# Scatter-adds of the source sums spread over three tables in DRAM, and x1 read from SBUF in the bilinear stage

## The edit

There are three tables instead of two. The table of the j-th scatter-add of group n is (j + n mod 2) mod 3, and each waits for the one before it on its own table. The count of landed scatter-adds that others wait for is worked out anew. The third table is cleared in the softmax stage like the two others, which is 44 more transfers of 144 KB. The bilinear stage loads three tables, so as many loads as before, since x1 is no longer loaded: DVE and GpSimd read it from `x1s`. PE transposes and adds three tables, with three matmuls of 128 x 128 for two, in each of 98 packs. Node stage 0 stores nothing.

```diff
-TABLES = 2
+TABLES = 3
@@ which scatter-adds have landed, and their table
         def landed(k, i, c):
-            return i * GJ + (GJ * c + TABLES - 1 - k) // TABLES
+            even = len(range(k, GJ, TABLES))
+            both_groups = even + len(range((k - 1) % TABLES, GJ, TABLES))
+            return (i + c // 2) * both_groups + c % 2 * even
+        def table_of(n, j):
+            return (j + n % 2) % TABLES
+        def x1_of(i, c):
+            return x1s[:, bass.ds((2 * i + c) * W, W)]
@@ loads and stores of the node stages
-        node_loads = [..., [(xin, x1_t), (ain, sums[0]), (rin, sums[1])], ...]
+        node_loads = [..., [(xin, sums[0]), (ain, sums[1]), (rin, sums[2])], ...]
-        node_store = [x1_t, x2_t, h_t, x3_t, out]
+        node_store = [None, x2_t, h_t, x3_t, out]
@@ GpSimd
                     for j in range(GJ):
-                        t = n * GJ + j
-                        if t >= TABLES:
-                            pool.wait_ge(added[t % TABLES], 16 * (t // TABLES))
-                        pool.indirect_dma_start(sums[t % TABLES],
+                        k = table_of(n, j)
+                        if sent[k]:
+                            pool.wait_ge(added[k], 16 * sent[k])
+                        sent[k] += 1
+                        pool.indirect_dma_start(sums[k],
...
-                        multiply(pool, pool_prod[k - 1], raw[k - 1], xin[c][:, :], g, k).then_inc(b_pool, 1)
+                        multiply(pool, pool_prod[k - 1], raw[k - 1], x1_of(i, c), g, k).then_inc(b_pool, 1)
@@ PE, turn
-                pe.matmul(ps[0][...], ain[c % 2][:, g * P:(g + 1) * P], ident, start=True, stop=False)
-                pe.matmul(ps[0][...], rin[c % 2][:, g * P:(g + 1) * P], ident, start=False, stop=True).then_inc(b_tps, 1)
+                for table in (xin, ain, rin):
+                    last = pe.matmul(ps[0][...], table[c % 2][:, g * P:(g + 1) * P], ident,
+                                     start=table is xin, stop=table is rin)
+                last.then_inc(b_tps, 1)
@@ DVE, bilinear stage
-                multiply(dve, prod[n_par(c, g)], bank_of(0), xin[c % 2][:, :], g, 0).then_inc(b_read[0], 1)
+                multiply(dve, prod[n_par(c, g)], bank_of(0), x1_of(i, c), g, 0).then_inc(b_read[0], 1)
-                dve.tensor_tensor(vv[:, :], zz, xin[c][:, :], ALU.add).then_inc(v_done, 1)
+                dve.tensor_tensor(vv[:, :], zz, x1_of(i, c), ALU.add).then_inc(v_done, 1)
```

More of the change, by code:

```diff
@@ L112, in dram @@
             return nc.dram_tensor(name, shape, dt).ap()
-        x1_t, x2_t, h_t, x3_t = (dram(n, [NP, F]) for n in ("x1_t", "x2_t", "h_t", "x3_t"))
+        x2_t, h_t, x3_t = (dram(n, [NP, F]) for n in ("x2_t", "h_t", "x3_t"))
         ft_t = dram("ft_t", [NP + EP, F])
@@ L273, in build_program @@
         ft_scattered = pair("ft_scattered")
-        sum_in, rel_in, added = pair("sum_in"), pair("rel_in"), pair("added")
+        sum_in, rel_in, added = pair("sum_in"), pair("rel_in"), [sem(f"added{k}") for k in range(TABLES)]
         y_zero, blk_done, turned_done, expand_ps, masked_done, red_done, y_done_all = (
@@ L389, in build_program @@
         NODE_PHASES = 5
-        node_loads = [[(xin, x), (ain, ft_t)], [(xin, x1_t), (ain, sums[0]), (rin, sums[1])], [(xin, x2_t), (ain, None)],
+        node_loads = [[(xin, x), (ain, ft_t)], [(xin, sums[0]), (ain, sums[1]), (rin, sums[2])], [(xin, x2_t), (ain, None)],
                       [(xin, h_t), (ain, None)], [(rin, x3_t), (ain, None)]]
         late_loads = {3: (rin, x2_t), 4: (xin, x3_t)}
-        node_store = [x1_t, x2_t, h_t, x3_t, out]
+        node_store = [None, x2_t, h_t, x3_t, out]
         loads_before = [sum(len(n) for n in node_loads[:k]) * NODE_HALF for k in range(NODE_PHASES + 1)]
@@ L516, in step @@
                     wait(y_done, node_count(ph, i, c) + 1)
-                    made = yout[c][:, :] if ph else x1s[:, bass.ds((2 * i + c) * W, W)]
-                    sp.dma_start(rows(node_store[ph], i, c), tiled(made)).then_inc(stored[c], 16)
+                    if ph:
+                        sp.dma_start(rows(node_store[ph], i, c), tiled(yout[c][:, :])).then_inc(stored[c], 16)
                     if inside(i, c + 2, NODE_TILES):
@@ L531, in node_stage @@
                 for c in range(2):
-                    wait(stored[c], 16 * NODE_HALF * (ph + 1))
+                    if ph:
+                        wait(stored[c], 16 * NODE_HALF * ph)
             def sum_by_source(key_t, key_row):
@@ L579, in _ @@
             for k in range(TABLES):
-                wait(added[k], 16 * GJ * GROUPS // TABLES)
+                wait(added[k], 16 * landed(k, 0, GROUPS))
             node_stage(1)
@@ L631, in sum_by_source @@
                 pool.wait_ge(sums_zero, 16 * CLEARS * TABLES)
+                sent = [0] * TABLES
                 for n in range(GROUPS):
@@ L635, in sum_by_source @@
                     for j in range(GJ):
-                        t = n * GJ + j
-                        if t >= TABLES:
-                            pool.wait_ge(added[t % TABLES], 16 * (t // TABLES))
-                        pool.indirect_dma_start(sums[t % TABLES],
+                        k = table_of(n, j)
[3 more added lines that the diff above has]
+                        pool.indirect_dma_start(sums[k],
                                                 bass.IndirectOffsetOnAxis(ap=sidx[n % 2][:, j:j + 1], axis=0),
-                                                cmb[n % 2][:, j, :], None, compute_op=ALU.add
-                                                ).then_inc(added[t % TABLES], 16)
+                                                cmb[n % 2][:, j, :], None, compute_op=ALU.add).then_inc(added[k], 16)
             def sum_by_destination(k, table):
                 for b in range(2):
-                    pool.wait_ge(stored[b], 16 * NODE_HALF * (k + 2))
+                    pool.wait_ge(stored[b], 16 * NODE_HALF * (k + 1))
                 if k == 0:
@@ L659, in bilinear @@
             def bilinear(i, c):
-                wait_loaded(pool, 1, i, c)
                 for g in range(PACKS):
@@ L1099, in turn @@
                     pe.wait_ge(b_tsb, n - 1)
[L1100 to L1103, removed]
+                for table in (xin, ain, rin):
+                    last = pe.matmul(ps[0][:, 512 * par_:512 * par_ + P], table[c % 2][:, g * P:(g + 1) * P], ident,
+                                     start=table is xin, stop=table is rin)
+                last.then_inc(b_tps, 1)
             def bilinear(i, c):
@@ L1357, in wait_yout @@
             def wait_yout(ph, i, c):
-                if ph or later(i, c, 2):
-                    dve.wait_ge(stored[c], i * 16 + 16 * NODE_HALF * ph)
+                if ph > 1 or later(i, c, 2):
+                    dve.wait_ge(stored[c], i * 16 + 16 * NODE_HALF * (ph - 1))
             def norm(ph, n_norm, i, c, v, between=()):
@@ L1570, in first_pair @@
                 n = pack_count(i, c, g)
-                if g == 0:
-                    wait_loaded(dve, 1, i, c)
                 dve.wait_ge(b_ps, 4 * n + 1)
```

## What the kernel has to compute

```python
# 100000 nodes, 16 features, 50000 edges; four layers, each followed by a layer norm
x = _layernorm(x + _L0(x, edge_attr_16, ..., src, dst))     # edge softmax; gives x1
x = _layernorm(x + _L1(x, [src, dst], W_tp, weight, bias))  # bilinear: the change acts here; gives x2
x = _layernorm(x + _L2(x, [src, dst], ...))                 # two GIN convolutions
x = _layernorm(x + _L3(x, src, dst, edge_type_8, ...))      # GRU

def _L1(x, (row, col), W_tp, weight, bias):
    messages = einsum('eu,ev,uvw->ew', x[row], x[col], W_tp)
    out = zeros_like(x).at[row].add(messages)
    return out @ weight.T + bias
```

## The kernel as it stood

| what | before |
|---|---|
| time, median of three | 5447.12 us |
| profiled execution: time, span | 5444.44 us, 5442.6 us |
| busy over the span: PE, DVE, ACT, POOL | 3274.5, 3795.1, 1641.6, 3080.9 us |
| 2000 to 2200 us (scatter-adds): PE, DVE, POOL busy, of 200 us | 77.70, 91.36, 146.01 us |
| 2600 to 2800 us (bilinear stage): PE, DVE, POOL busy, of 200 us | 160.03, 198.76, 114.80 us |
| 2600 to 2800 us: granted clock of PE; 2000 to 2200 us | 0.91; 0.55 |
| instructions that wait for scatter-adds besides POOL's own: DVE L1458, ACT L770 | 352.0, 221.3 us |

### Profiler output for the unedited kernel

The page is one execution under the profiler, slowest core; times in us unless marked ns, Lnnn a source line. Parts: engine busy times, 40 slices in busy tenths (PEclk is TensorE's granted clock), DMA queues, the critical chain, the costliest instruction groups (busy, mean ns, idle before and its releaser), DMA issues.

```text
span 5442.6 us, 56112 instructions
## 1 busy us (share of the span) xinstructions
PE 3274.5 (60%) x12161; PEld 2405.8 (44%) x12161; DVE 3795.1 (70%) x6342; ACT 1641.6 (30%) x4066; POOL 3080.9 (57%) x2659
## 2 busy tenths in 40 slices
PE   5888888888614333333787534454444444876586
PEld 2444444444414333333666434443344324776432
DVE  5999999999776444443999845654556675555588
ACT  2555555555432111111333201111111341222143
POOL 2677776777603777776555577734777106777000
PEclk9999999999995555556998755667566565567698
DMA  3111111111152333332111100022000230000122
GB/s 92 31 38 38 37 35 35 38 38 35 33 149 52 52 52 52 52 44 34 48 47 42 33 7 7 7 71 77 7 7 7 84 99 12 7 7 7 31 84 74
DMA packets 407366, 231.38 MB, mean 43 GB/s; under 512 B 127146, under 2 KB 372078, under 8 KB 407234
## 3 DMA queue, kind: packets, MB, share of 16 engines
q1 hardware_dynamic: 287954, 210.36, 13.7%
q0 software_dynamic: 119296, 19.68, 6.6%
HBM read 152.10 MB, written 58.47 MB: 39 GB/s over the span
## 4 chain that ended last, share of the span: by engine, by line
POOL 31%; DVE 28%; issue 19%; DMA 9%; PE 8%; ACT 2%; SPq 1%; DVEq 1%; POOLq 0%; ACTq 0%
POOL extra L655 18%; POOL sums L639 8%; DMA sums<-cmb,sidx 5%; DVE arena L1590 5%; POOL xg L619 3%; PE ps L1074 2%; DVE arena L1312 2%; DVE arena L1336 2%; DVE arena L1532 2%; PE ps L983 2%; POOL ft_t L608 2%; DMA edge_in<-far_row 2%; DVE ps L1306 1%; DVE arena L1320 1%; DVE st L1368 1%
## 5 line engine op out<-in xcount | busy, mean ns | idle before, releaser
L1074 PE MATMUL ps<-arena 128*128 128x128 f32 x2976 | 681.1, 421 | 735.6 <-DVE arena L1515 663.2
L655 POOL DMA_INDIRECT extra<-x_t,srci x784 | 778.3, 993 | 527.6 <-issue 527.6
L1074 PEld LDWEIGHTS ps<-arena 128*128 128x128 f32 x2976 | 632.5, 323 | 776.7 <-issue 776.7
L639 POOL DMA_INDIRECT sums<-cmb,sidx x392 | 614.5, 1568 | 428.1 <-ACT cmb L770 206.8
L983 PE MATMUL ps<-edge_in,wl 17*128 17x512 f32 x784 | 704.4, 1076 | 67.2 <-DMA edge_in<-far_row 65.0
L1532 DVE TENSOR_TENSOR arena<-arena,ps 128x128 f32 x1488 | 428.0, 288 | 366.5 <-PE ps L1074 187.7
L619 POOL DMA_INDIRECT xg<-in_x,xidx x392 | 472.6, 1206 | 317.9 <-DVE xp L1294 197.8
L1021 PE MATMUL ps<-arena 128*128 128x128 f32 x992 | 227.4, 422 | 601.8 <-DVE arena L1399 601.8
L608 POOL DMA_INDIRECT ft_t<-fts,fidx x392 | 507.6, 1295 | 139.4 <-issue 117.8
L655 POOL DMA_INDIRECT extra<-h_t,srci x392 | 383.4, 978 | 248.1 <-issue 248.1
L821 ACT ACTIVATE ps<-extra 128x16 f32 x1488 | 171.2, 168 | 1065.8 <-SPq L572 868.7
(11 more groups left out here) (198 smaller groups left out, 6197.3 us busy)
## 6 DMA issues: line engine op xcount, KB each, us to landing
edge_in<-far_row SPq DMA_DIRECT2D x98, 256.0 KB
ain<-in_src_row SPq DMA_DIRECT2D x56, 448.0 KB, 3.9
xin<-x_t SPq DMA_DIRECT2D x42, 448.0 KB, 4.8
ain<-arena SPq DMA_DIRECT2D x42, 448.0 KB, 5.1
arena<-rel_t SPq DMA_DIRECT2D x63, 256.0 KB, 4.0
sums<-zero SPq DMA_DIRECT2D x88, 144.0 KB
x_t<-yout SPq DMA_DIRECT2D x28, 448.0 KB, 3.3
extra<-x_t,srci POOLq DMA_INDIRECT x784, 2.4
```

The costliest lines, as they stand in the source:

```text
L639: pool.indirect_dma_start(sums[t % TABLES], bass.IndirectOffsetOnAxis(ap=sidx[n % 2][:, j:j + 1], axis=0), cmb[n % 2][:, j, :], None, comp ...
L655: pool.indirect_dma_start(dy[:, t, :], None, table, bass.IndirectOffsetOnAxis(ap=srci[:, t:t + 1], axis=0)).then_inc(d_gathered[n % QUEUE] ...
L1074: last = pe.matmul(ps[2][:, j * P:(j + 1) * P], oneh[b][:, j * P:(j + 1) * P], placed[b][:, j * P:(j + 1) * P], start=True, stop=True)
```

## On the chip

The kernel now needs 1.6% less time.

The changed kernel takes 5362.58 us (median of four, 5358.86 to 5366.55) against 5447.21 us for the kernel before (median of four, 5445.19 to 5455.07): a ratio of 0.9842, 95% interval 0.9825 to 0.9859, so 85 us less. The forecast was 5362 us.

A forecast was written before the change was run, and what follows sets the result against it. GpSimd's scatter-adds, waiting for landings, were taken to set the pace between 1697.0 and 2531.2 us. The sum was 5447 - 98 - 3 + 13 + 3 = 5362 us, predicted between 5338 and 5394 us.

The forecast's parts named there:

- The mechanism: Scatter-add stretch: 5.23 us from one start exceeds two places of 1.86 us; three tables allow 5.58 us, so nearly all waits go.
- the landings of about 5 us: Scatter-add stretch: GpSimd's waits, 114.6 us in 62, are for these landings while a later group's key rows load.
- The first term: Scatter-add stretch, 834 us: nearly all landing waits go with three tables, about 98 us off.
- The floor in the same prediction: Scatter-add stretch: 392 scatter-adds at 1.86 us each, 729 us, towards which the 834 us shrink.
- its 15 us: Scatter-add stretch: waits left for the longest landings, which take 6 us and more.
- 3 us for the last store: Node stage's last store of x1, 2.98 us on the chain, goes; the stage's other stores give nothing.
- The clears: Ahead of the edge stage's sometimes late load: 44 more clears for the third table, 0.3 us each, cost 13 us.
- The 3 us of the bilinear stage: Bilinear stage, DVE busy 198.76 of 200 us: one more PE matmul per pack, about 0.2 us, counted as 3 us cost.
- The way to be slower: Clears delay edge loads and DVE, some 1.5 us each; groups paced by DVE, PE, ACT; only 30 us won: about 5485 us.

## Looking back

### Why the prediction was right, and where its terms were off

**The main cause of the gain is the third table in the rotation.** With everything else of the change kept and the scatter-adds sent to two of the three tables, the kernel took 5442.41 us; with three, on the same chip, 5364.76 us. GpSimd's wait for landings fell from 99.5 us to 16.8 us, and the stretch of scatter-adds from 823.6 to 744.9 us. The mechanism is the one forecast: GpSimd starts a scatter-add every 1.86 us, one in a group of seven (the second) takes about 5.4 us from its start to its landing (the median of the 13 on the chain between 2000 and 2200 us, before), two places are 3.72 us and three are 5.58 us. So before the change the fourth of a group waited for the second (53 of 62 waits, 111.4 of 114.6 us), and with three tables the fifth waits for it, mostly by a few tenths of a us. The scatter-add is no faster (1552 ns, landing 3.1 us after issue in the median, before and after); it is only waited for later.

**That each must wait at all** is by the Trainium skill, page "DMA: Bandwidth & Descriptors", section "Rules for kernel authors", because an accumulating DMA "reads its destination and writes it later, and nothing holds the bytes in between". No run here went without the wait.

**Slow landings from the key loads: half shown.** The prediction put the landings of about 5 us down to the loads of key rows at that moment. Two broadcast loads are issued then, the key row and the slot row. With them cut to a seventh and an eighth of their bytes, in a kernel with two tables in which every group adds to the same rows, the waits fell from 105.3 to 50.9 us and the stretch from 822.6 to 769.6 us. The rest of the delay stayed; its cause is open, and so is the share of each load. The Trainium skill, page "DMA: Bandwidth & Descriptors", section "Issuing engines are not separate DMA queues", says that DMAs of all issuing engines run on the same 16 DMA engines; the halved waits agree.

**The first term was mis-sized: 98 us forecast off the stretch, 90.0 measured (834.2 to 744.2).** I took all of the wait but 15 us as gain (114.6 - 15 is 99.6 us, which I put as 98), and the waits that stayed were 17.8 us, near enough. But a wait of 1.85 us replaces the 0.3 us of issue that other scatter-adds have before them, and where it goes, the issue comes back: issue rose from 106.7 to 114.3 us. The floor in the same prediction, 392 x 1.86 = 729 us, plus its 15 us gives 744 us, which is what was measured.

**It was also put down wholly to the rotation.** On one chip the rotation gave 78.7 us of the stretch, and the rest of the change 8.8 us (832.4 to 823.6), although it alters no instruction of that stretch. These are single traces, and the same kernel with the rotation undone had 815.4 us on another chip, so the 8.8 us are not a firm size. With only the x1 part made and two tables, the kernel took 0.9970 of the time before (0.9957 to 0.9982), 15 us less, where the prediction counted 3 us for the last store. That store did leave the chain: the first scatter-add came 205.3 us after the first sum of node stage 0 before, and 203.0 us after the change. Why the stretch gets shorter is open; that the tables lie elsewhere in DRAM once the x1 array is gone is a guess that was not tried. Which rows are added to may move it too: with x1 stored and loaded as before but every group adding to the same rows it took 822.6 us, against 832.4 to 834.2 us in three traces of the kernel before, none of them taken beside it.

**The clears were over-priced in the traces that make up the result: 13 us forecast.** In three pairs of traces, before against after (the first profiles, and two pairs from one chip each), the softmax stage ended 0.7 us earlier, 0.1 us earlier and 2.8 us later with the 44 more clears. The clears do delay the edge loads, since PE's wait for them rose from 64.2 to 84.4 us, but DVE, which paces that stage, waited 61.4 and 61.8 us for PE. On another chip, of the kernels that rotate over two tables, the one that clears a third ended the stage at 1493.5 us and the three that do not at 1483.3, 1483.6 and 1484.9 us. So the cost differs, from nothing to 10 us, and what decides it is open.

**The 3 us of the bilinear stage were right in size and wrong in cause.** I counted the third matmul of a pack. From the first to the last of its 14 final sums the stage took 510.4 us before and 513.4 us after, but also 513.3 us with two matmuls per pack and x1 read from SBUF. The longer time lies in DVE: in a stretch of 350 us its bias addition takes 1308 ns in the mean instead of 1209, and the last multiplication 1845 instead of 1743, though neither reads x1. The traces show where these 0.10 us are: both instructions start while a multiplication on GpSimd runs, and they end 0.93 to 0.96 us after that one has ended, in all 26 cases of either kernel. With the change they start earlier against it (the bias addition 0.36 us ahead of its end for 0.25), so the added time reads as a longer wait for GpSimd and not as slower work. In the last tile no such multiplication runs beside them, and both take 1.09 us in either kernel. Over the 14 tiles the two add up to 2.0 us. No run took GpSimd's multiplications away, and why the two instructions start earlier against them, and where the third microsecond goes, is open.

The total of 5362 us against 5362.58 measured thus owes something to luck: 8 us too much gain in the stretch, some 13 us too much cost for the clears, and some 5 us lost behind the bilinear stage (2338.4 us to the end before, 2343.3 after) that were not foreseen and are within what two runs of the kernel before differ by there (2338.4 and 2347.1).

The way to be slower (each clear passed on to DVE in full, and groups paced by the round through DVE, PE and ACT and not by the landings) did not come about. ACT waited 270.3 us for scatter-adds and DVE 262.4 us, but GpSimd waited for ACT just once, for the first group.

### What to carry to other kernels

A chain of dependent DMAs that rotates over n buffers stalls when a landing takes longer than n issue intervals, and it is the slow landings that count, not the median: here 3.1 us in the median would have suited two tables (3.72 us), and one landing in seven of about 5.4 us made GpSimd wait 114.6 us in 392 scatter-adds. Count the gain of a removed wait net of the issue gap that comes back in its place, or straight from the floor (count times interval plus the waits that stay). Price added transfers at the engine that paces the stage, not at the first one that waits for them: here PE waited 20 us more and DVE 0.4 us more. Where an instruction that the change leaves alone takes longer, look in the timeline at what ran beside it on other engines before you call it slower.

### What the runs showed of the hardware that was not expected

- Two DVE instructions that the change does not touch took longer in the bilinear stage, by 0.10 us each. The kernel before, then the changed one, on one chip (line, shapes, count, busy us, mean ns):

```profile
L1386 DVE TENSOR_TENSOR yout<-xm,st 128x896 f32<-128x896 f32 x9 | 15.7, 1743 | 0.8
...
L1599 DVE TENSOR_TENSOR arena<-arena,prm 128x896 f32<-128x896 f32 x9 | 10.9, 1209 | 0.3
```

```profile
L1397 DVE TENSOR_TENSOR yout<-xm,st 128x896 f32<-128x896 f32 x9 | 16.6, 1845 | 0.8
...
L1608 DVE TENSOR_TENSOR arena<-arena,prm 128x896 f32<-128x896 f32 x8 | 10.5, 1308 | 0.3
```

  Each runs beside a multiplication on GpSimd. In the timelines of the two kernels the second of a pair of them ends at 2772.83 and 2687.22 us. The bias addition starts 0.24 and 0.37 us ahead of that end, and ends 0.95 and 0.94 us behind it:

```profile
2770.76 2.07 POOL L384 TENSOR_TENSOR extra<-arena,xin 128x512 f32<-128x512 f32 x2 [1.24 <-DVE arena L1590]
2772.59 1.19 DVE L1599 TENSOR_TENSOR arena<-arena,prm 128x896 f32<-128x896 f32 x1
```

```profile
2685.14 2.08 POOL L394 TENSOR_TENSOR extra<-arena 128x512 f32<-128x512 f32 x2 [1.25 <-DVE arena L1599]
2686.85 1.31 DVE L1608 TENSOR_TENSOR arena<-arena,prm 128x896 f32<-128x896 f32 x1
```

  The lag of 0.93 to 0.96 us holds for all 26 cases in each kernel, whether the DVE instruction lasts 1.19 or 1.90 us; without such a multiplication beside it, it lasts 1.09 us.

- A stretch of 832 us whose instructions are the same on every engine differed by 8.8 us between two kernels on one chip, and GpSimd's waits for landings in it were 110.9 and 99.5 us. One of these kernels had 823.6 us on this chip and 815.4 us on another, so single traces of such a stretch do not settle a difference of that size.
